# A six-block decoder on one core: bf16 parts in the feed-forward block, cross projections inside the quantisation, context values inside a layer norm

## The diff under test

The feed-forward block takes its integer weights as bf16 and splits `x` and the hidden values into three bf16 parts each (`x3`, `h3`): ScalarE casts the high and middle part, VectorE takes the rests. Each product is summed over the three parts. The down products of one 512-token group are issued between the gate and up products of the next, and the loops over groups are unrolled. The weights are converted before the cross attention. The cross attention's key projection and ten of its fourteen value products are issued right after attention one, ahead of the quantised result's transposes; the other four come after the output projection, and GpSimd adds the value bias. The value products of attention two are issued before the end of linear attention's residual adds, are copied by ScalarE and get their bias from GpSimd; GpSimd's `pads` before attention two wait for the last normalised tile. The operand loads of both 16-head attentions start as soon as their parts are there. The attention's last `reciprocal` also signals that `KT` and its neighbours are free.

```diff
-        hT0 = at(0, M0 * 512).rearrange("p (m s) -> p m s", m=M0)
-        sg = [at(3072 + i * 512, 512) for i in range(2)]
+        wb = at(27608, 2304).bitcast(BF16)
+        wg = wb[:, 0:KD * F0].rearrange("p (k n) -> p k n", k=KD)
+        wu = wb[:, KD * F0:2 * KD * F0].rearrange("p (k n) -> p k n", k=KD)
+        wd = wb[:, 2 * KD * F0:].rearrange("p (m n) -> p m n", m=M0)
+        x_half = XT[:, :, :].rearrange("p k s -> p (k s)")
+        x3 = [x_half[:, 0:S].bitcast(BF16).rearrange("p (k s) -> p k s", k=KD),
+              x_half[:, S:2 * S].bitcast(BF16).rearrange("p (k s) -> p k s", k=KD),
+              at(19720, S).bitcast(BF16).rearrange("p (k s) -> p k s", k=KD)]
+        h3 = [[at(off + 1536 * p_, 1536).bitcast(BF16).rearrange("p (m s) -> p m s", m=M0) for p_ in range(3)]
+              for off in (0, 29912)]
+        hval = [at(13192 + i * 512, 512) for i in range(2)]
+        hrest = [at(14216 + i * 512, 512) for i in range(2)]
+        xrest = [at(15240 + i * 512, 512) for i in range(2)]
+        sg = [at(16264 + i * 512, 512) for i in range(2)]
...
             def operands(A, keys_of):
-                for h in range(NB):
-                    load_queries(A, h)
-                    keys_of(h)
...
+            RA.emptied(sp_, "qk0", 3)
+            keys0(0)
+            keys0(1)
+            RA.all_emptied(sp_, "qk0")
+            load_queries(S0, 0)
+            load_queries(S0, 1)
+            load_queries(S0, 2)
+            keys0(2)
             sp_.wait_ge(s["pads"], 13)
-            RA.all_emptied(sp_, "qk0")
             operands(S0, keys0)
...
-            sp_.wait_ge(s["km_loaded"], 16 * 4 * NB)
-            sp_.wait_ge(s["low_done"], 5 + 16)
+            sp_.wait_ge(s["low_done"], 5 + 8)
+            for h in range(NB):
+                keys1(h)
+            sp_.wait_ge(s["low_done"], 5 + 12)
+            for h in range(NB):
+                load_queries(S1, h)
             operands(S1, keys1)
...
+            def cross_inputs(name, first, last_):
+                for n, (j, x0, x1) in enumerate(VX[first:last_]):
+                    b = RA.to_fill(pe, name, n)
+                    for k in range(KD):
+                        last = pe.matmul(b[:, x0:x1], ctxT[:, k, P * j:P * j + P], wx0[:, 2, k, x0:x1],
+                                         start=k == 0, stop=k == KD - 1)
+                    last.then_inc(RA.full, 1)
+            pe.wait_ge(s["ld_wx"], 144)
+            pe.wait_ge(s["ld_ctx"], 16)
+            for o in range(KD):
+                for c in range(4):
+                    w = min(512, CP - 512 * c)
+                    b = RA.to_fill(pe, "kT", 4 * o + c)
+                    for k in range(KD):
+                        last = pe.matmul(b[:, 0:w], wx0[:, 1, k, P * o:P * o + P], ctxT[:, k, 512 * c:512 * c + w],
+                                         start=k == 0, stop=k == KD - 1)
+                    last.then_inc(RA.full, 1)
+            cross_inputs("vxa", 0, 10)
...
+            cross_inputs("vxb", 10, CT + 1)
             transpose_tiles("xT0", X, normed=0)
-            for o in range(KD):
-                for c in range(4):
...
+            RA.all_emptied(pe, "xT0")
+            pe.wait_ge(s["v0_ready"], 2)
...
+            def ff0_transposes(i):
+                for k in range(KD):
+                    o = RA.to_fill(pe, "xT1", 2 * i + k)
+                    if i:
+                        pe.wait_ge(s["xr_done"], 2 * i + k - 1)
+                    for q in range(4):
+                        if k == 0:
+                            pe.wait_ge(s["normed"], T + 4 * i + q + 1)
+                        last = pe.transpose(o[:, P * q:P * q + P], X[:, 4 * i + q, P * k:P * k + P], identf[:, :])
+                    last.then_inc(RA.full, 1)
+            def gate_up(i, m):
+                e = M0 * i + m
+                if e >= 2:
+                    pe.wait_ge(s["gu_ready"], e - 1)
+                for w, o in ((wg, bank[4 + 2 * (m % 2)]), (wu, bank[5 + 2 * (m % 2)])):
+                    for k in range(KD):
+                        for n in range(3):
+                            last = pe.matmul(o, w[:, k, P * m:P * m + P], x3[n][:, k, 512 * i:512 * i + 512],
+                                             start=k == 0 and n == 0, stop=k == KD - 1 and n == 2)
+                last.then_inc(s["h_ready"], 1)
+            def ff0_down(i, half):
+                pe.wait_ge(s["hl_done"], M0 * i + M0)
+                for q in (2 * half, 2 * half + 1):
+                    o = RD.to_fill(pe, "down", 4 * i + q)
+                    for m in range(M0):
+                        for n in range(3):
+                            last = pe.matmul(o[:, 0:D], h3[i % 2][n][:, m, P * q:P * q + P], wd[:, m, :],
+                                             start=m == 0 and n == 0, stop=m == M0 - 1 and n == 2)
+                    last.then_inc(RD.full, 1)
+            pe.wait_ge(s["w_conv"], 1)
+            ff0_transposes(0)
+            for i in range(4):
+                pe.wait_ge(s["xl_done"], 2 * i + 2)
+                for m in range(M0):
+                    gate_up(i, m)
+                    if m == 0 and i < 3:
+                        ff0_transposes(i + 1)
+                    if m in (2, 3) and i:
+                        ff0_down(i - 1, m - 2)
             RA.all_emptied(pe, "xT1")
-            with pe.Fori(0, 4) as i:
-                for m in range(M0):
...
+            pe.wait_ge(s["add_done"], T // 2 - 2)
+            for n, (j, x0, x1) in enumerate(VX):
+                b = RA.to_fill(pe, "v1", n)
+                for k in range(KD):
+                    last = pe.matmul(b[:, x0:x1], ctxT[:, k, P * j:P * j + P], wx1[:, 2, k, x0:x1],
+                                     start=k == 0, stop=k == KD - 1)
+                last.then_inc(RA.full, 1)
             pe.wait_ge(s["add_done"], T // 2)
...
+            copy_inputs("vxa", 0, 10)
+            copy_transposed("yiT", xiT, bf=True)
+            copy_inputs("vxb", 10, CT + 1)
...
+            def h_high(e):
+                i, m = e // M0, e % M0
+                act.wait_ge(s["gu_ready"], e + 1)
+                if i >= 2:
+                    act.wait_ge(RD.full, RD.start["down"] + 4 * (i - 1))
+                act.activation(h3[i % 2][0][:, m, :], hval[e % 2], ACT.Copy).then_inc(s["hh_done"], 1)
+            def h_middle(e):
+                i, m = e // M0, e % M0
+                act.wait_ge(s["hr_done"], e + 1)
+                act.activation(h3[i % 2][1][:, m, :], hrest[e % 2], ACT.Copy).then_inc(s["hm_done"], 1)
+            for n in range(2):
+                x_high(n)
+            for n in range(2):
+                x_middle(n)
+            for e in range(4 * M0 + 2):
+                i, m = e // M0, e % M0
+                if e < 4 * M0:
+                    act.wait_ge(s["h_ready"], e + 1)
+                    act.activation(sg[e % 2], bank[4 + 2 * (m % 2)], ACT.Silu,
                                    scale=1.0 / 127.0).then_inc(s["sg_ready"], 1)
+                if 1 <= e <= 4 * M0:
+                    h_high(e - 1)
+                if e >= 2:
+                    h_middle(e - 2)
+                if i < 3 and m == 1:
+                    x_high(2 * i + 2)
+                    x_high(2 * i + 3)
+                if i < 3 and m in (2, 3):
+                    x_middle(2 * i + m)
...
+            copy_values(0, 7)
             root(4)
+            copy_values(7, CT + 1)
             cast_blocks(0)
             copy_transposed("xT3", XT)
             cast_blocks(8)
-            RD.all_emptied(act, "v1")
+            act.wait_ge(s["v1_ready"], 1)
             attention(S1, v_1, lambda h: h)
...
+            for name, x0, x1 in (("vxa", 0, 10), ("vxb", 10, CT)):
+                RA.all_emptied(pool, name)
+                x = v0[:, x0:x1, :]
+                pool.tensor_tensor(x, x, rows[:, 0, :].unsqueeze(1).broadcast_to([P, x1 - x0, D]),
+                                   ALU.add).then_inc(s["v0_ready"], 1)
             pool.wait_ge(s["kf_ready"], 2)
             pool.tensor_copy(ksacc, kfr[0]).then_inc(s["ks_acc"], 1)
             for t in range(1, T):
...
-            pool.wait_ge(s["add_done"], T // 2)
+            pool.wait_ge(s["normed"], 4 * T)
             pads(13, False)
+            RA.all_emptied(pool, "v1")
+            pool.wait_ge(s["pads"], 23)
+            pool.tensor_tensor(v_1, v_1, rows[:, 4, :].unsqueeze(1).broadcast_to([P, CT, D]),
+                               ALU.add).then_inc(s["v1_ready"], 1)
...
+            dve.wait_ge(s["ld_ff0"], 16)
+            dve.tensor_copy(wb, w_ff0.bitcast(I32)).then_inc(s["w_conv"], 1)
...
-            dve.wait_ge(s["ld_ff0"], 16)
-            dve.tensor_copy(w_ff0, w_ff0.bitcast(I32)).then_inc(s["gu_ready"], 1)
...
+            def h_value(e):
+                m = e % M0
+                dve.wait_ge(s["sg_ready"], e + 1)
+                if e >= 2:
+                    dve.wait_ge(s["hr_done"], e - 1)
```

(130 more changed lines are left out.)

15 lines of the change are left out of this document (5 added, 10 removed).

## The program it belongs to

```python
x = _layernorm(x + _L0_attn_ref(x, ...))                  # x is 2048 x 256
x = _layernorm(x + _L0_xattn_ref(x, ctx_1024, ...))       # ctx is 1601 x 256
x = _layernorm(x + _L0_ffn_ref(x, ...))
x = _layernorm(x + _L1_attn_ref(x, ...))                  # linear attention
x = _layernorm(x + _L1_xattn_ref(x, ctx_1024, ...))       # 16 heads of 16
x = _layernorm(x + _L1_ffn_ref(x, ...))

def bitlinear(x, w):            # of the first attention, also its output projection
    gamma = max(max(abs(x), -1), eps) / 127; x_q = round(clip(x / gamma)) * gamma
    return x_q @ (ternary(w)).T * alpha

def _L0_xattn_ref(query, keys, Wq, bq, Wk, bk, Wv, bv, mask):
    q, k, v = query @ Wq + bq, keys @ Wk + bk, keys @ Wv + bv
    return softmax(where(mask == 0, -1e9, q @ k.T / sqrt(D))) @ v

def _L0_ffn_ref(x, w_gate, w_up, w_down):       # integer weights in -127..127, 768 hidden
    h = silu(x @ (w_gate / 127).T) * (x @ (w_up / 127).T)
    return h @ (w_down / 127).T

def _L1_xattn_ref(hidden_states, context, attention_mask, q_w, q_b, k_w, k_b, v_w, v_b):
    q, k, v = (split_heads(y) for y in (hidden_states @ q_w.T + q_b, context @ k_w.T + k_b, context @ v_w.T + v_b))
    return merge_heads(softmax(where(attention_mask > 0, -inf, q @ k.T / sqrt(16))) @ v)
```

## The kernel as it stood

| | before |
|---|---|
| time, median of 3 runs | 2214.18 us (2213.6 to 2220.83) |
| the profiled execution: its time, its span | 2217.61 us, 2215.8 us |
| mean granted TensorE clock | 0.927 |
| busy: TensorE matmul, VectorE, ScalarE, GpSimd | 1883.7, 1466.9, 1042.7, 66.1 us |
| first scores product of attention one | at 125.6 us |
| quantisation after attention one | 602.5 to 618.9 us |
| cross attention starts on its queries | 677.4 us |
| first and last feed-forward product | 935.4, 1066.6 us |
| layer norm four, all tiles | 1342.0 to 1354.4 us |
| first scores product of attention two | 1404.2 us |

### Profiler output for the unedited kernel

One profiled execution on the slowest core, in us unless ns is written; L12 is line 12 of the kernel. 1 busy time (PEld: TensorE's weight loads), 2 busy tenths in 40 slices (PEclk: granted clock), 3 DMA queues, 4 the chain that ended last, 5 costly groups with the idle time before them and its releaser, 6 DMA issues.

```text
span 2215.8 us, 67209 instructions
## 1 busy us (share of the span) xinstructions
PE 1883.7 (85%) x30476; PEld 1198.7 (54%) x30476; DVE 1466.9 (66%) x2013; ACT 1042.7 (47%) x1856; POOL 66.1 (3%) x43
## 2 busy tenths in 40 slices
PE   2269999999859999799999996799999999992796
PEld 1226666666436666555545443356666666651696
DVE  4758888888455555422312436789999999957797
ACT  3417777777722322311100003168888888892332
POOL 1000000000000000000131002000000000000000
PEclk8559999999969999899999998789999999996898
DMA  3021111111011111200000000200101111010000
GB/s 129 0 44 24 31 31 31 32 31 32 3 72 45 59 44 59 86 0 0 0 0 0 1 0 1 40 16 16 30 16 30 25 21 29 17 51 1 1 0 39
DMA packets 24042, 60.33 MB, mean 27 GB/s; under 512 B 13416, under 2 KB 13928, under 8 KB 22888
## 3 DMA queue, kind: packets, MB, share of 16 engines
q1 hardware_dynamic: 23784, 56.38, 10.6%
HBM read 29.99 MB, written 2.10 MB: 14 GB/s over the span
## 4 chain that ended last, share of the span: by engine, by line
PE 74%; DVE 16%; ACT 5%; issue 4%; DVEq 1%; DMA 1%; POOL 0%; SPq 0%; ACTq 0%
PE ps L472 13%; PE ps L493 11%; PE ps L509 11%; DVE mxp L1377 5%; PE ps L608 4%; PE ps L630 4%; PE ps L926 4%; PE ps L663 4%; ACT arena L1005 3%; PE ps L802 3%; PE ps L739 3%; PE ps L704 2%; PE ps L713 2%; PE ps L671 2%; PE ps L437 1%
## 5 line engine op out<-in xcount | busy, mean ns | idle before, releaser
L1005 ACT ACTIVATE arena<-ps 128x512 f32<-128x512 f32 x1472 | 780.2, 568 | 300.3 <-PE ps L493 197.9
L1377 DVE TENSOR_REDUCE mxp<-ps 128x1 f32<-128x1024 f32 (+4 forms) x896 | 824.4, 953 | 146.4 <-PE ps L478 65.3
L493 PE MATMUL ps<-arena 99*32 99x512 bf16 (+3 forms) x5888 | 560.0, 369 | 10.9 <-ACT arena L1005 9.5
L509 PE MATMUL ps<-arena 128*32 128x128 f32 (+3 forms) x11776 | 560.1, 265 | 0.1
L472 PE MATMUL ps<-arena 97*32 97x512 bf16 (+4 forms) x6656 | 470.6, 356 | 70.5 <-DVE mxp L1377 55.6
L509 PEld LDWEIGHTS ps<-arena 128*32 128x32 f32 x11776 | 318.8, 110 | 164.8 <-issue 2.0
L472 PEld LDWEIGHTS ps<-arena 97*32 97x32 bf16 x6656 | 162.7, 98 | 204.0 <-DVE mxp L1377 120.5
L493 PEld LDWEIGHTS ps<-arena 99*32 99x32 bf16 x5888 | 156.9, 94 | 63.7 <-ACT arena L1005 34.0
L608 PE MATMUL ps<-arena 128*128 128x512 f32 (+1 forms) x256 | 93.8, 520 | 7.8 <-DVE X L1478 5.8
L630 PE MATMUL ps<-arena 128*128 128x256 f32 (+1 forms) x416 | 92.7, 380 | 1.6 <-ACT arena L1074 1.6
L926 PE MATMUL ps<-arena 128*128 128x128 f32 x768 | 91.9, 277 | 0.1
(11 more groups left out here) (209 smaller groups left out, 1894.7 us busy)
## 6 DMA issues: line engine op xcount, KB each, us to landing
arena<-arena SPq DMA_DIRECT2D x288, 64.0 KB, 2.5
arena<-in_mask SPq DMA_DIRECT2D x16, 800.5 KB, 4.4
arena<-arena SPq DMA_DIRECT2D x96, 52.0 KB, 2.2
arena<-in_w_lin SPq DMA_DIRECT2D x1, 4096.0 KB, 12.3
arena<-in_w_ff SPq DMA_DIRECT2D x1, 2304.0 KB, 8.7
X<-in_x SPq DMA_DIRECT2D x1, 2048.0 KB, 7.8
arena<-arena SPq DMA_DIRECT2D x128, 2.0 KB
out_x<-X SPq DMA_DIRECT2D x1, 2048.0 KB, 6.3
```

Source lines behind the costliest of these rows:

```text
L493: last = pe.matmul(o[G * g:G * g + G, lo:QC], KT[h % NB][0:KROWS, P * j + G * g:P * j + G * g + G], QT[h % NB][0:KROWS, c * QC + lo:c * QC ...
L509: last = pe.matmul(o[G * g:G * g + G, P * c + G * b0:P * c + P], V[h % 2][:, j, :], Pr[u % 4].rearrange("p (b g i) -> p b g i", b=4, g=4)[ ...
L1005: act.activation(Pr[u % 4][:, lo:QC], SU[u % 2][:, lo:QC], ACT.Exp, scale=A["scale"]).then_inc(A["pr"], 1)
L1377: dve.tensor_reduce(mxp[:, t, a0 // 1024:a0 // 1024 + 1], o[:, 0:w], AX.X, ALU.max).then_inc(RW.free, 1)
```

## Expected

Where the change acts, TensorE was taken to set the pace or stand idle while VectorE works alone. Terms 35 + 21 + 16 + 6 = 78 us took 2214 to 2136 us, range 2118 to 2158 us.

## On the chip

Faster: a run takes 3.1% less time than it did.

The changed kernel takes 2146.8 us (median of 4, 2144.48 to 2148.31) against 2214.62 us (median of 4, 2213.6 to 2220.83) for the kernel before: a ratio of 0.9687, 95% interval 0.9666 to 0.9708, so it is 64.7 to 74.0 us faster. The profiled execution took 2144.48 us, with a span of 2142.7 us.

What follows compares the result with a forecast made beforehand.

Steps and rivals of the forecast that it cites:

- Feed-forward: First feed-forward block: bf16 products, early weight cast and fewer transpose waits, less the added splits, save 35 us in all.
- one bf16 pass costs a quarter of an f32 product: Feed-forward products: one bf16 pass taken at a quarter of f32, so three passes cost 94 us for 126 us.
- TensorE sets the pace: Feed-forward block: VectorE has about 2.8 us of work per chunk, TensorE 3.8 us, so TensorE stays the slower.
- the products' term: Feed-forward gate, up and down products: three bf16 passes in place of f32 take 31 us less.
- The net of 4 us for everything else: Feed-forward: weight cast (2.5 us) and most transpose waits leave the path; first split and six short operations join it.
- Cross projections: Cross attention's key and value products: 20 of 24 us move under the 16.4 us quantisation; net 21 us less.
- the overrun: Before cross attention: the 20 us of moved products outlast the quantisation by some 3 us.
- the four value products left between the output projection and the norm cost nothing of note: Before cross attention: four value products stay before the norm; only the 3 us past the quantisation was given back.
- Attention two: Before the second attention: 12 us of value products move into the norm, which loses fill stalls; counted as 16 us.
- delay the operand loads a little: Before the second attention: the later fills disturb key splits and hold loads back slightly; no separate size given.
- Attention one: Start of the first attention: first operands no longer wait for the last fill before eleven DMA issues, 6 us less.
- The strongest way to a slower kernel: Feed-forward: bf16 stream at 1.2 GHz throughout, 94 us become 188, kernel about 2230 us; chance of slower 0.03.

## Afterwards

### Why the prediction was right in its direction and 11 us too low

The prediction was 2136 us with a range of 2118 to 2158 us; 2146.8 us lies inside. It summed four terms to 78 us; the medians show 67.8 us (interval 64.7 to 74.0 us), the traces 73.1 us.

The main cause of the gain is the first feed-forward block: the kernel with that block put back as it was takes 2177.96 us against 2146.8 us, 31.2 us of the 67.8. Of these, 21.6 us are the arithmetic, three bf16 products for one f32 product, and 9.5 us the order (in the traces 19.5 and 12.9 us of 32.5: weights converted early, transposes and down products between gate and up products), since the kernel with the new order with f32 arithmetic takes 2168.44 us.

- Feed-forward, forecast 35 us: 32.5 us in the traces. The forecast put 31 us on the products and 4 us net on everything else: weight cast and waits for transposes off the path, splits of values onto it. The step that one bf16 pass costs a quarter of an f32 product held, at 216 ns against 867 ns for 512 columns and 109 to 114 ns against 443 ns for 256. The step that TensorE sets the pace held too: from 929 to 993 us it is busy 63.93 of 64 us, though the other engines have the splits to do. What was mis-sized is the products' term: in one and the same order they gained 27.5 us, not 31. Of the missing 3.9 us the clock at the end of the block took 1.9 us: the chain of splits before the last down products leaves TensorE idle for 5 us, the granted clock is then 0.80 on average, and the last 72 products take 9.93 us where the two halves of an earlier group took 4.10 and 3.93 us. The rest is not divided further. The net of 4 us for everything else came out as 4.9 us: the new order alone took 12.9 us off in the traces, far more than was counted, and the splits put 4.5 us on at the start and 3.5 us at the end. The forecast priced neither of these two by itself, so that their net came out near is in part luck.
- Cross projections, forecast 21 us: 18.2 us in the traces; with key and value projections put back behind the norm the kernel took 2166.89 us, 20.1 us more. Moving 24 us of products under the quantisation worked, and the overrun, forecast at 3 us, was 2.4 us: the copies of the quantised result's transposes end at 620.3 us, 25.5 us after attention one instead of 23.1 us. What failed is the step that the four value products left between the output projection and the norm cost nothing of note. ScalarE empties them before it takes the root that the norm waits for, and the table load for the root comes behind them, 1.28 us that had been hidden in idle time. Variance ready at 639.3 us, root begun at 642.61 us: together with the overrun the first normalised tile comes 5.4 us later behind attention one, where the forecast gave back 3 us.
- Attention two, forecast 16 us: 15.6 us in the traces; with the old place of fills, value products and loads the kernel took 2159.38 us, 12.6 us more. The size was right and the account of it half so. The norm's tiles fell from 12.2 to 6.0 us once the fills stood behind them, and the norm ended 5.7 us earlier behind the last output transpose; 2.0 us of what it could have gained went to the root, which waits here too behind ScalarE's copies of value products. From the norm's end to the first product the stretch shrank by 9.9 us, from 49.8 to 39.9 us, and not by the 12 us of the value products. The step that failed is the path: the forecast had the fills "delay the operand loads a little" and took the projections for the end of the stretch. It is the chain of ten fills, twelve mask copies and 24 loads that ends last. Leaving out GpSimd's bias add, which held one VectorE subtraction for 7.2 us, changed nothing (2146.01 us). Starting the fills 11 us earlier did not shorten the stretch either but made it 11 us longer (2155.61 us), because the norm, then beside fills and bias add, takes 18.75 us. That the sum came within 0.4 us is in part luck, since the delay by the fills was guessed and not worked out.
- Attention one, forecast 6 us: 6.3 us between the traces. In the chain of the changed kernel five query loads from 113.65 us stand before the first product, where the last fill, to 116.13 us, and eleven loads stood. It was not tried by itself.
- The strongest way to a slower kernel, a feed-forward stream at the 1.2 GHz clock, did not occur: from 929 to 993 us, with TensorE busy all the time, the granted clock is 1.00, the level of 2.4 GHz. It was below that only at the start (0.50 on average from 893 to 902 us, beside the norm; the first twelve passes took 5.16 us where twelve later took 2.59 us) and behind the 5 us of idle time.
- About half of the 11 us, 5.3 us, lies between traces and medians and is no step of the sum at all. The profiled execution of before, from which the terms were read, took 2217.61 us, 3.0 us above its median, and that of after 2144.48 us, 2.3 us below its own. Against the traces, the sum of 78 us is 4.9 us too large.

Left open: attention one's loads by themselves, and how attention two's part divides between the later fills, the value products and the early loads.

### What to carry to other kernels

When small work is moved under an idle engine, look at each engine's queue that it passes through: the four value products cost TensorE nothing that mattered, but ScalarE took them ahead of the one small root the norm was waiting for. When parts replace f32 products, count the gain per product and the loss at the two ends of the block apart: here 27.5 us were gained in the products and 8.0 us lost at the ends, where the splits have nothing to hide under. Where a wait is moved later to free an engine, follow what hangs on it: here the fills left the norm alone and became the start of the chain that ends last, and were still worth it.

### What the runs showed of the hardware

A VectorE instruction can stand still for the whole length of a GpSimd instruction, and it depends on both kinds. Beside GpSimd's fills (ten MEMSETs, six of them 1.8 us each) the f32 TENSOR_SCALAR tiles of the norm went from 6.0 us for sixteen to 12.2 us, while TENSOR_TENSOR subtractions of two SBUF operands kept their 0.68 us. Beside GpSimd's TENSOR_TENSOR of 7.27 us such a subtraction took over 7 us, and with that instruction left out 0.68 us. The Trainium skill (SBUF — State Buffer, Who interferes with whom) says that a VectorE instruction with two SBUF inputs contends with a GpSimd instruction that reads SBUF and not with one that only writes it, and that 2-port modes, which `tensor_scalar` can enter, contend with either; the traces agree in all three cases, though none shows in which mode the norm's tiles ran.

Issuing a DMA costs its queue 0.59 us for each key and query load, but 0.75 to 0.92 us for each of the twelve mask copies, 9.7 us for twelve that are on the path. The table load for the root took 1.28 us.

Executions of one kernel differ with the granted clock: of before, one with a mean of 0.930 had a span of 2211.9 us and one with 0.923 a span of 2223.2 us, the shortest and the longest of seven.
